# Output products in three f16 passes, the values' bias on value rows, and the first values of a quad after turn and scores

### What is the reference?

```python
lv  = (xn @ Wlv + blv)                               # value rows, 16 heads of 128
pl  = softmax(local scores)                          # over 256 keys in the window
ctx_local  = pl @ lv
ctx_sparse = softmax(top 8 compressed scores) @ cv
merged = (ctx_sparse + ctx_local) * 0.5
s   = merged.reshape(B, S, 16 * 128) @ Wo + bo       # output products
out = x + s * silu(ffn(xn))
```

### What does the change do?

The context bank is now emptied twice: ScalarE writes its f16 rounding `ctx_h`, then VectorE the f16 remainder `ctx_l`. `Wo` is split likewise once per group, on ScalarE (`output_high`) and GpSimd (`output_low`), at steps 7, 20, 38 and 52. Each output product becomes three f16 products (`split_product`: high by high, high by low, low by high). The values' bias is no longer added to the context. It is loaded as a third row block of `qkb_in` and added by VectorE where ScalarE only copied the value rows. On TensorE, the values that open a quad move behind the turn and the scores of their step. The buffer `y` goes from 6 to 5 parts, and `f_a` shares the memory of `f_g`.

```diff
+WO_STEPS = (7, 20, 38, 52)
-        qkb_in = sb("qkb_in", [P, 2, W], F32)
-        bvh = sb("bvh", [P, NH], F32)
+        qkb_in = sb("qkb_in", [P, 3, W], F32)
-        YB, SB, FB = 6, 2, 4
+        YB, SB, FB = 5, 2, 4
-        ctx_f = sb("ctx_f", [P, 2, HG, P], F32)
+        ctx_h, ctx_l = sb("ctx_h", [P, 2, HG, P], F16), sb("ctx_l", [P, 2, HG, P], F16)
+        woh, wol = sb("woh", [P, 2, HG, HID], F16), sb("wol", [P, 2, HG, HID], F16)
...
+                load_bias(g, 2)
...
+            def output_low(g):                       # GpSimd
+                pool.wait_ge(wo_hi, g + 1)
+                heads = slice(g * HG, g * HG + HG)
+                if g >= 2:
+                    pool.wait_ge(proj_done, PLACE[WOUT, (g - 1) * QT - 1] + 1)
+                pool.tensor_tensor(wol[:, g % 2, :, :], wof[:, heads, :], woh[:, g % 2, :, :],
+                                   ALU.subtract).then_inc(wo_lo, 1)
...
-            def v_rows(n):                           # ScalarE
-                act.wait_ge(proj_done, PLACE[VAL, n] + 1)
-                act.activation(vf[:, j, :, :].rearrange("p h d -> p (h d)"), bank_of(VAL, n)[:, :],
-                               ACT.Copy).then_inc(v_done, 1)
+            def output_high(g):                      # ScalarE
+                act.wait_ge(wo_in, 16)
+                heads = slice(g * HG, g * HG + HG)
+                act.activation(woh[:, g % 2, :, :], wof[:, heads, :], ACT.Copy).then_inc(wo_hi, 1)
+
+            def context_high(q):                     # ScalarE, at the end of the step, after turned_rows
+                act.wait_ge(pv_done, (q + 1) * HG)
+                if q >= 2:
+                    act.wait_ge(proj_done, PLACE[WOUT, q - 2] + 1)
+                act.activation(ctx_h[:, q % 2, :, :], X[:, :].rearrange("p (h s) -> p h s", h=HG),
+                               ACT.Copy).then_inc(ctx_hi, 1)
...
-            def context(q):                          # VectorE
-                dve.tensor_tensor(ctx_f[:, q % 2, :, :], X[:, :].rearrange("p (h s) -> p h s", h=HG),
-                                  per_head(bvh[:, g * HG:g * HG + HG]), ALU.add).then_inc(ctx_done, 1)
+            def context_low(q):                      # VectorE
+                dve.wait_ge(ctx_hi, q + 1)
+                dve.tensor_tensor(ctx_l[:, q % 2, :, :], X[:, :].rearrange("p (h s) -> p h s", h=HG),
+                                  ctx_h[:, q % 2, :, :], ALU.subtract).then_inc(ctx_done, 1)
+
+            def v_rows(n):                           # VectorE
+                dve.wait_ge(b_in[2], 16 * (g + 1))
+                dve.wait_ge(proj_done, PLACE[VAL, n] + 1)
+                dve.tensor_tensor(vf[:, j, :, :].rearrange("p h d -> p (h d)"), bank_of(VAL, n)[:, :], qkb_in[:, 2, :],
+                                  ALU.add).then_inc(v_done, 1)
...
             def attention_out(q):                    # TensorE
                 bank_ = turn_of(WOUT, q)
                 pe.wait_ge(ctx_done, q + 1)
...
                 for h in range(HG):
-                    ins = pe.matmul(bank_[:, 0:HID], ctx_f[:, q % 2, h, :], wof[:, q // QT * HG + h, :], start=(h == 0),
-                                    stop=(h == HG - 1))
+                    to = q // QT % 2
+                    ins = split_product(bank_[:, 0:HID], (ctx_h[:, q % 2, h, :], ctx_l[:, q % 2, h, :]),
+                                        (woh[:, to, h, :], wol[:, to, h, :]), h == 0, h == HG - 1)
...
-                if 0 <= m - LAG_PV < TILES:
+                new_quad = (m - LAG_PV) % HG == 0
+                if 0 <= m - LAG_PV < TILES and not new_quad:
                     values(m - LAG_PV)
                 if 0 <= m - LAG_TURN < TILES:
                     turn(m - LAG_TURN)
                 if 0 <= m + 1 < TILES:
                     scores(m + 1)
+                if 0 <= m - LAG_PV < TILES and new_quad:
+                    values(m - LAG_PV)
```

More of the change, by code:

```diff
@@ L71 @@
 SM, SM_COLS = layout((("kw", D), ("qw", D), ("kws", ROT), ("qws", ROT), ("wcmp", HID), ("bcmp", 1), ("bk", D),
-                      ("wkv", KC * 2 * D), ("bv", D), ("bo", HID), ("bvt", NH), ("qwt", 1), ("kwt", 1)))
+                      ("wkv", KC * 2 * D), ("bv", D), ("bo", HID), ("qwt", 1), ("kwt", 1)))
 CS, CS_COLS = layout((("ident", P), ("keep", P), ("next", P), ("group", CT), ("had", P), ("natural", C // P * C)))
@@ L247, in program @@
         f_th = sb("f_th", [P, 2, HW], F32)
-        f_a, f_g = sb("f_a", [P, HID], F32), sb("f_g", [P, HID], F32)
+        f_g = sb("f_g", [P, HID], F32)
+        f_a = f_g
         def par(name, rows=slice(0, P)):
@@ L281, in program @@
         w_in = [sem("wq_in"), sem("wk_in"), sem("wv_in")]
-        b_in = [sem("bq_in"), sem("bk_in")]
+        b_in = [sem("bq_in"), sem("bk_in"), sem("bv_in")]
+        wo_hi, wo_lo, ctx_hi = sem("wo_hi"), sem("wo_lo"), sem("ctx_hi")
         w2_in, wo_in, xr_in, o_out = sem("w2_in"), sem("wo_in"), sem("xr_in"), sem("o_out")
@@ L288, in program @@
         plain_one, plain_done = sem("plain_one"), sem("plain_done")
-        bv_done = sem("bv_done")
         ln_stats, ln_aggr, ln_log, ln_rstd, xn_rows = (
@@ L376, in load_bias @@
             def load_bias(g, a):
-                if g:
+                if g and a == 2:
+                    sp.wait_ge(v_done, g * KT)
+                elif g:
                     sp.wait_ge(biased, UNIT[(QRY, KEY)[a], g - 1, (QT - 1, KT - 1)[a]] + 1)
@@ L398, in _ @@
             load_weights(0, 2)
+            load_bias(0, 2)
             load_weights(1, 1)
@@ L415, in _ @@
                     load_weights(g + 1, 0)
+                load_bias(g, 2)
+                if g + 1 < NG:
                     load_weights(g + 1, 2)
@@ L549, in _ @@
                             weights_low(g, a, k)
+                if m in WO_STEPS:
+                    output_low(WO_STEPS.index(m))
                 if m in BUTTERFLY_STEPS:
@@ L571, in squares @@
                                y[:, n % YB, :, :].rearrange("p h d -> p (h d)"), ACT.Square).then_inc(squared, 1)
-            def v_rows(n):
-                act.wait_ge(proj_done, PLACE[VAL, n] + 1)
-                g, j = divmod(n, KT)
-                if g:
-                    act.wait_ge(pv_done, keys_before(g, j))
-                act.activation(vf[:, j, :, :].rearrange("p h d -> p (h d)"), bank_of(VAL, n)[:, :],
-                               ACT.Copy).then_inc(v_done, 1)
+            def output_high(g):
+                act.wait_ge(wo_in, 16)
+                heads = slice(g * HG, g * HG + HG)
+                if g >= 2:
+                    act.wait_ge(proj_done, PLACE[WOUT, (g - 1) * QT - 1] + 1)
+                act.activation(woh[:, g % 2, :, :], wof[:, heads, :], ACT.Copy).then_inc(wo_hi, 1)
[5 more added lines that the diff above has]
+                               ACT.Copy).then_inc(ctx_hi, 1)
             def factors(n):
@@ L757, in _ @@
             act.wait_ge(late_in, 32)
-            act.activation(bvh[:, :], par("bvt"), ACT.Copy, scale=0.5).then_inc(bv_done, 1)
             plain_weights()
@@ L792, in _ @@
                 for kind, n in JOBS[m]:
-                    if kind == VAL:
-                        v_rows(n)
-                    elif kind == TURN:
+                    if kind == TURN:
                         high(n)
@@ L805, in _ @@
                     turned_rows(m - LAG_TURN)
+                if m in WO_STEPS:
+                    output_high(WO_STEPS.index(m))
+                if (q := CONTEXT_AFTER.get(m - LAG_PV)) is not None:
+                    context_high(q)
         @block.vector
@@ L840, in low @@
                     dve.tensor_tensor(l, of, h, ALU.subtract).then_inc(lo_done, 1)
-            def context(q):
[L844 to L850, removed]
-                dve.tensor_tensor(ctx_f[:, q % 2, :, :], X[:, :].rearrange("p (h s) -> p h s", h=HG),
-                                  per_head(bvh[:, g * HG:g * HG + HG]), ALU.add).then_inc(ctx_done, 1)
+            def context_low(q):
[3 more added lines that the diff above has]
+            def v_rows(n):
+                g, j = divmod(n, KT)
+                dve.wait_ge(b_in[2], 16 * (g + 1))
+                dve.wait_ge(proj_done, PLACE[VAL, n] + 1)
+                if g:
+                    dve.wait_ge(pv_done, keys_before(g, j))
+                dve.tensor_tensor(vf[:, j, :, :].rearrange("p h d -> p (h d)"), bank_of(VAL, n)[:, :], qkb_in[:, 2, :],
+                                  ALU.add).then_inc(v_done, 1)
             def top8(m):
@@ L1090, in _ @@
                         low(n)
+                    elif kind == VAL:
+                        v_rows(n)
                     elif kind in (FFU, DOWN):
@@ L1101, in _ @@
                 if (q := CONTEXT_AFTER.get(m - LAG_PV)) is not None:
-                    context(q)
+                    context_low(q)
         @block.tensor
@@ L1315, in attention_out @@
                 pe.wait_ge(ctx_done, q + 1)
-                if q == 0:
-                    pe.wait_ge(wo_in, 16)
```

(13 more changed lines are left out.)

### What does the profiler show before the change?

The page is one execution under the profiler, slowest core; times in us unless marked ns, Lnnn a source line. Parts: engine busy times, 40 slices in busy tenths (PEclk is TensorE's granted clock), DMA queues, the critical chain, the costliest instruction groups (busy, mean ns, idle before and its releaser), DMA issues.

```text
span 333.0 us, 6811 instructions; the slowest of 8 cores (328.9 to 333.0 us)
## 1 busy us (share of the span) xinstructions
PE 307.9 (92%) x2110; PEld 249.3 (75%) x2110; DVE 237.4 (71%) x880; ACT 229.8 (69%) x609; POOL 180.9 (54%) x272
## 2 busy tenths in 40 slices
PE   8399978879999999999899899999999999999874
PEld 8297864557878887786787767587877878988763
DVE  0868547889786958586999898858697566654541
ACT  1244646789797868696788678869787676865650
POOL 2226525766856553656789978676565253522130
PEclk9879999999999999999999999999999999999999
DMA  6995260203200200007001000300000000000000
GB/s 157 292 337 184 65 252 1 66 31 95 65 1 2 64 2 0 33 10 262 16 0 50 16 3 31 95 3 3 1 3 0 2 0 2 2 2 16 4 20 26
DMA packets 6563, 18.43 MB, mean 55 GB/s; under 512 B 608, under 2 KB 2784, under 8 KB 6016
## 3 DMA queue, kind: packets, MB, share of 16 engines
q1 hardware_dynamic: 6528, 18.00, 17.1%
HBM read 17.48 MB, written 0.52 MB: 54 GB/s over the span
## 4 chain that ended last, share of the span: by engine, by line
PE 73%; DVE 11%; ACT 9%; issue 4%; DMA 2%; POOL 0%; DVEq 0%; ACTq 0%; POOLq 0%
PE proj L1110 16%; PE context L1195 14%; PE proj L1320 9%; PE score L1110 8%; PE proj L1299 7%; PE turn L1178 6%; PE proj L1310 4%; PE proj L1147 3%; DMA wof<-x 2%; ACT pt L677 2%; DVE ctx_f L851 1%; DVE ss L822 1%; PE proj L1284 1%; ACT prob L628 1%; ACT f_th L650 1%
## 5 line engine op out<-in xcount | busy, mean ns | idle before, releaser
L450 POOL TENSOR_TENSOR y<-rot 128x256 f32<-128x256 f32 x36 | 26.3, 730 | 68.7 <-ACT sq L570 67.4
L677 ACT ACTIVATE pt<-turn 128x512 f32<-128x512 f32 (+1 forms) x64 | 34.6, 540 | 33.8 <-PE turn L1178 33.7
L469 POOL TENSOR_SCALAR prob<-prob,rden 128x256 f32<-128x256 f32 x64 | 30.6, 478 | 31.2 <-DVE rden L894 31.0
L1195 PEld LDWEIGHTS context<-pt,cvf 128*128 128x128 f32 x192 | 29.3, 190 | 15.7 <-ACT pt L677 11.7
L442 POOL TENSOR_TENSOR rot<-y,tabc 128x256 f32<-128x256 f32 x36 | 26.2, 728 | 24.4 <-DVE y L817 15.3
L1195 PE MATMUL context<-pt,cvf 128*128 128x128 f32 x192 | 33.3, 282 | 6.2 <-DVE ctx_f L851 3.4
L1195 PE MATMUL context<-pt,vf 128*128 128x128 f32 x256 | 39.0, 275 | 0.0
L628 ACT ACTIVATE prob<-sloc,nm,rq 128x256 f32<-128x256 f32 x64 | 38.1, 595 | 0.0
L861 DVE MAX8 st<-score 128x8 f32<-128x224 f32 (+3 forms) x64 | 22.2, 346 | 19.3 <-PE score L1110 19.3
L1178 PE MATMUL turn<-cs,prob 128*128 128x128 f32 x224 | 34.9, 273 | 0.0
L1195 PEld LDWEIGHTS context<-pt,vf 128*128 128x128 f32 x256 | 33.7, 192 | 0.0
(11 more groups left out here) (155 smaller groups left out, 849.7 us busy)
## 6 DMA issues: line engine op xcount, KB each, us to landing
wst<-wqkv SPq DMA_DIRECT2D x12, 512.0 KB, 3.7
qkb_in<-qkb SPq DMA_DIRECT2D x8, 256.0 KB, 3.6
wof<-wo SPq DMA_DIRECT2D x1, 2048.0 KB, 7.9
stage<-w1t SPq DMA_DIRECT2D x1, 1024.0 KB, 13.9
stage<-w3t SPq DMA_DIRECT2D x1, 1024.0 KB, 16.3
stage<-w2t SPq DMA_DIRECT2D x1, 1024.0 KB, 6.5
wof<-x SPq DMA_DIRECT2D x1, 640.0 KB, 7.4
w2f<-tables SPq DMA_DIRECT2D x1, 528.0 KB, 11.5
```

Source lines behind the costliest of these rows:

```text
L450: pool.tensor_tensor(of[:, :, 0:ROT], rot1[:, :, :], rot2[:, :, :, :].rearrange("p h a d -> p h (a d)"), ALU.add).then_inc(rotated, 1)
L469: pool.tensor_scalar(prob[:, h, C:W], prob[:, h, C:W], rden[:, h, 1:2], 1.0, ALU.mult, ALU.mult).then_inc(p_ready, 1)
L677: act.activation(pt[:, i, 0:cols], T[:, 0:cols], ACT.Copy).then_inc(pt_ready, 1)
L1195: ins = pe.matmul(X[:, h * P:h * P + P], v, pt[:, i, cols], start=(n == 0), stop=(n == len(jobs) - 1))
```

### What were the times without the change?

| what | value |
|---|---|
| time, median of 3 runs | 334.32 us (334.32 to 334.92) |
| the profiled execution: its own time, and span | 334.83 us, 333.0 us |
| spans of the eight cores | 328.9 to 333.0 us |
| TensorE matmul busy | 307.9 us (92%) |
| VectorE busy | 237.4 us (71%) |
| ScalarE busy | 229.8 us (69%) |
| GpSimd busy | 180.9 us (54%) |
| the chain that ended last | PE 73%, DVE 11%, ACT 9%, issue 4%, DMA 2% |
| largest lines of that chain | PE proj L1110 16%, PE context L1195 14%, PE proj L1320 9% |
| ScalarE copy of a 128x512 bank (pt, L677) | 540 ns each |

### Faster or slower?

Slower: a run takes 1.5% more time than it did.

| | time, us | ratio to before, 95% interval |
|---|---|---|
| before | 334.45 (334.32 to 334.92) | |
| after the change | 339.94 (338.76 to 340.00) | 1.015 (1.0121 to 1.0178) |

The kernel became 5.5 us slower. The profiled execution after took 340.0 us, its slowest core 337.8 us, the other seven 331.8 to 336.3 us.

The account below looks back on a forecast made before the run. TensorE was taken to set the loop's pace, busy 92% of the span, except where VectorE is as full. The sum was 334.3 - 6.9 - 1 + 3 + 0.2, or 329.6 us; predicted 329.5 us, range 325 to 333 us.

Parts of the forecast that it names:

- The product: Output product of a quad on TensorE: twelve f16 passes, 1.30 us for 1.73 us, saving 6.9 us over sixteen quads.
- The emptying: Context bank: first values' 3.4 us wait, turn and scores now ahead, against a 0.54 us ScalarE copy; 1 us gained.
- an engine busy 71% with room for more: VectorE in the loop: most of the 13.6 us of added value rows fits its idle time, except from 160 to 200 us.
- Value rows on VectorE: Twenty value rows at 0.68 us move to VectorE, also keeping the three result banks longer; 3 us charged in all.
- The end: Kernel's end, copy then subtraction in sequence: gains a pass of about 0.6 us, loses 0.43 us; 0.2 us more.
- The strongest way to the other side: VectorE sets the loop's pace, all 13.6 us of value rows on the path, about 341 us; slower given 0.10.

### Why was the prediction wrong?

The forecast was 329.5 us and faster; measured were 339.94 us against 334.45 us, slower by 1.5% (1.2 to 1.8%). The main cause is the second pass over the context bank. The change empties that one bank with a ScalarE copy and then a VectorE subtraction where one VectorE pass had done. With a single VectorE pass in the changed kernel, TensorE's work being the same, the time was 327.75 us, 6.5 us faster than before; so the second pass and the way through ScalarE cost about 12 us (11 us between cores of equal granted clock) and turn the gain into a loss.

Step by step:

- **The product: 0.43 us saved a quad, 6.9 us in all.** This held on TensorE. Twelve f16 passes took 1.31 us where the f32 product took 1.73 us, and with a single emptying pass TensorE was busy 300.9 us where it had been 307.9 us. How much of that alone comes off the time no run shows: the 6.5 us gained with the single pass hold the new order of the values too. The Trainium skill says in "FP8 and Floating Point Precision", section "TensorE Precision Notes", that a true f32 product makes four passes through the array. The trace agrees: an f32 product of 256 columns takes two records of 0.216 us, 0.43 us, and an f16 pass of as many columns 0.11 us, about a quarter.
- **The emptying: a ScalarE copy more and the new order "about cancel", 1 us gained.** This is the step that failed: in place of 1 us gained, the longer emptying cost about 12 us, and the new order had about 3 us to set against it. With the first values put back ahead of turn and scores the changed kernel took 343.14 us, so the order did gain. But it was set against a delay of one copy for one waiter, the first values. The pass has a second waiter, which the trace of before did not name among those that waited for the emptied bank: VectorE's next select, which reads a tile's scores and frees their bank, stands behind it on VectorE, and the next scores on TensorE need that bank. After the change the first values waited 0.7 us where it had been 3.4 us, and the scores waited 11.7 us for the select where it had been 3.5 us. VectorE itself stood 17.0 us until ScalarE had written its half. The price of the copy was a little low as well: the 0.54 us are a mean of copies of 384 and of 512 columns, and the copy of the bank took 0.60 us.
- **The place, not the load.** The prediction treated VectorE as an engine busy 71% with room for more, except from 160 to 200 us. Behind a quad's last values it has next to none: in the one quad read row by row, a key tile's remainder, the pass over the bank and the next select follow one another without a gap already before the change, and TensorE has a projection and a short transpose to do until it needs the select. The kernel before with nothing changed but that pass doubled, 11.0 us of work in sixteen pieces, took 10.1 us longer. There the first values paid, which stand ahead of the scores: their wait for the bank went from 3.4 to 10.8 us. On cores of equal granted clock the cost was 8.0 us; the rest went with a lower clock on the slowest cores. So both waiters are close behind the pass, and the order on TensorE decides which one pays.
- **Value rows on VectorE: 3 us charged.** Too much. The kernel before with twenty value rows moved to VectorE took 334.51 us beside 334.7 us, no difference (0.9971 to 1.0015), for more added work than the doubled pass. From 160 to 200 us, where the charge was made, VectorE was busy 38.8 of 40 us in the changed kernel with a single emptying pass, and TensorE idle only 0.6 us, where before the change it had been 2.6 us.
- **The end: 0.2 us more.** This held on seven cores. From the start of the last emptying to the core's end were 5.8 to 5.9 us before and 5.9 to 6.0 us after. On the slowest core it was 7.2 us, with a granted clock of 0.50 from 332 to 335 us.
- **The strongest way to the other side: all 13.6 us of value rows on the path, 341 us.** That 341 us lies near the measured 339.94 us is chance. VectorE does stand in the way, but not by that work: it cost nothing measurable in the kernel before, and with the value rows back on ScalarE the changed kernel was not clearly faster (338.89 us, interval overlapping).
- **How the wait moves.** Doing VectorE's subtraction a step later, behind the select, took the scores' wait down to 2.5 us and the kernel up to 346.45 us, as the next quad's first values then waited 17.0 us for the bank. So this reordering on VectorE's side did not win the loss back; others were not tried. With both passes on VectorE the kernel took about 337.8 us: about 2 us of the 12 us belong to ScalarE's place in line, the rest to two passes in a row.

The Trainium skill, in "Perfetto Trace Analysis", section "Optimization Strategy", says that the same gap repeating on the engine that should be saturated can mean that there is not enough PSUM for the next tile. That fits the waits of the first values for the kernel's only context bank, which come at most once a quad (nine of them, 10.8 us in all, in the kernel before with its pass doubled). In the changed kernel the longer wait is for a bank of the scores, which VectorE is late to free. A second context bank was not tried, so that it would help is not shown.

### What carries over to other kernels?

A pass that frees a buffer held once has a price set by what stands behind it, on its own engine and on the one that waits for the buffer, and not by its engine's idle share: 11.0 us of it here cost 10.1 us (8.0 us of that at equal granted clock), while twenty passes of the same length elsewhere on the same engine cost nothing measurable. Before splitting an emptying into two passes, follow both waiters through one period of the loop, with the place that each new instruction gets in its engine's line. Here the faster matmul was worth its saving only where the emptying kept its length.

### What did the runs show of the hardware?

One of VectorE's short instructions, on two columns, took almost as long as a GpSimd instruction beside it. Two rows of the changed kernel's timeline:

```profile
188.38 2.36 POOL L512 TENSOR_TENSOR stage<-stage 128x1024 f32<-128x1024 f32 x1
...
188.66 2.16 DVE L911 TENSOR_SCALAR nm<-st,nrq 128x2 f32<-128x2 f32 x1
```

The median of its group is 0.209 us. This one ends at 190.82 us, just after GpSimd's at 190.74 us. The Trainium skill, in "SBUF — State Buffer", section "SBUF: two separate sides", says that VectorE, in some of its operations, and GpSimd take a shared pair of ports for a whole instruction, and the other waits; the two rows agree with that. Such stalls were in the kernel before too, where the group's median was 0.210 us, its mean 0.373 us and its longest 2.161 us; no run separated their cost.
